# Attention row maxima: two VectorE instructions of 1024 keys in place of four of 512

## The chip, the cores and the metric

The kernel runs on one core of a Trainium2 chip. The metric is device time in microseconds for one execution of the whole program, the median of several runs. The engines named below are TensorE (PE for matmuls, PEld for its weight loads), VectorE (DVE), ScalarE (ACT), GpSimd (POOL) and SyncE (SP), which issues the DMAs. Each engine runs its own list of instructions in order, and semaphores tie the lists together.

## The reference

Four residual layers act on x, 2048 nodes of 256 features, each on a layer norm of x: a graph attention with one head, a mixture of four experts with low-rank adapters, a graph attention with eight heads of 64, and a mixture of eight linear experts. The change is in the third, whose core is:

```python
q = jnp.einsum('nd,hdk->hnk', node_matrix, Wqs)
k = jnp.einsum('nd,hdk->hnk', node_matrix, Wks)
v = jnp.einsum('nd,hdk->hnk', node_matrix, Wvs)
scores = jnp.einsum('hqk,hmk->hqm', q, k) * kd ** (-0.5)
scores = scores + IDENTITY_BIAS * eye - MASK_VAL * (1.0 - adj)
att = jax.nn.softmax(scores, axis=-1)
return jnp.einsum('hqm,hmk,hko->qo', att, v, Wo)
```

For each head, 2048 x 2048 scores get a mask, a softmax along the keys, and a product with the values. The row maximum that the softmax subtracts is what the changed lines compute.

## The kernel before

The eight heads of 2048 query rows are cut into 128 steps (STEPS), each one head and one tile of 128 query rows. Step t goes through the engines like this:

- `row_scores(t, ...)` on TensorE (L639) makes the 2048 scores of each row in four PSUM banks of 512 keys (PS[0] to PS[3]). Each bank takes two matmuls (L654, L655), with values split into a float16 high and low part. In the bank that holds the step's own nodes a third one (L659) adds the identity bias: four steps of every sixteen have it in bank 0, four in bank 1, four in bank 2, four in bank 3. TensorE counts each finished bank in `row_scored`.
- `row_maxima(t)` on VectorE (L1291) reads each bank, adds the mask, writes the sum to PF in on-chip memory and keeps the largest value (L1303). The instruction that reads the accumulator stands in the trace as DVE_READ_ACCUMULATOR2_ANT. Ahead of each there is a one-element memset (L977) that takes the semaphore waits. After it `row_read` is counted up, which frees the bank. A small reduction (L1309) over the partial maxima gives the negated row maximum RNEG.
- `row_exps(t)` on ScalarE (L914) does the exponential and the row sum. `row_high_part` (L922) and GpSimd's `row_parts` (L424, L430) split the first 1152 of the 2048 columns in two float16 parts, which DMAs transpose (L350, L354).
- The other 896 columns are transposed on TensorE two steps later: `row_turned(t)` (L662), seven float32 transposes (L668) into banks 4 and 5. `turned_high(t)` (L931) on ScalarE and `turned_low(t)` (L1313) on VectorE split them into two parts and so empty these banks.
- `row_products(t)` (L671) multiplies with the values four steps later: 48 matmuls of 64 columns (L683), into banks 6 and 7. Every second step VectorE takes the results of two steps (`take_heads`, L1321 and L1324).

The order of the work is written out by hand. TensorE's loop (L690) does in step t: scores of banks 0 and 1, then the transposes of step t-2, then scores of banks 2 and 3, then the products of step t-4. VectorE's loop (L1330) does in step t: `row_maxima(t)`, then `turned_low(t-2)`, and in every second step `take_heads`. ScalarE's loop (L936) does `turned_high(t-2)`, the exponential of t, and the high part of t. In steps 0 to 2 three tiles of the value projection are done beside this (`values_beside`).

Three waits matter. `row_turned(t)` waits for `turn_low` of step t-1, since it writes the banks that `turned_low` reads:

```python
pe.wait_ge(row_exp, t + 1)
if t >= 1:
    pe.wait_ge(turn_low, t)
```

`row_scores` waits in each bank for `row_read`, that is, until VectorE has read the same bank of the step before (L651). And on VectorE each L1303 waits for `row_scored` of its bank (L1301).

Of the kernel before, what the change touches and what calls it, by code (L numbers as in the profile page):

```python
# [10 lines left out]
ALU = mybir.AluOpType  # L11
ACT = mybir.ActivationFunctionType
AX = mybir.AxisListType
# [30 lines left out]
def gnn_moe_program(nc, x, adj, w_gnn0, g_bias, w_ffn0, lora_a, lora_bt, fc2, w_gnn1, wo, w_ffn1, expert_biases, mixer_b, out):  # L44
# [5 lines left out]
    C = 512  # L50
    NCH = N // C
# [14 lines left out]
    with ExitStack() as ctx:  # L66
        def sem(name):
            return ctx.enter_context(nc.semaphore(name))
# [4 lines left out]
        def sb(name, shape, dt=F32):  # L73
            return ctx.enter_context(nc.sbuf_tensor(name, shape, dt))
# [3 lines left out]
        MASK = sb("MASK", [P, NT, N], BF16)  # L78
        arena = sb("arena", [P, 486 * 64])

        def area(kib, words, dt=F32):
            a = arena[:, int(kib * 256):int(kib * 256) + words]
            return a if dt == F32 else a.bitcast(dt)
# [62 lines left out]
        PF = [area(16 + 8 * s, N) for s in range(3)]  # L146
# [39 lines left out]
        RMX = sb("RMX", [P, 2, NCH])  # L186
        RNEG = sb("RNEG", [P, 4])
# [8 lines left out]
        PS = [banks[:, b, :] for b in range(8)]  # L196

        def bank_range(b, cols):
            return banks[:, b:b + 2, :].rearrange("p b n -> p (b n)")[:, 0:cols]
# [30 lines left out]
        row_scored, row_read, row_shift, row_exp = (sem(n) for n in ("row_scored", "row_read", "row_shift", "row_exp"))  # L230
# [218 lines left out]
        def _(pe):  # L449
# [189 lines left out]
            def row_scores(t, chunks):  # L639
                h, i, s, u = t // NT, t % NT, t // NT % 2, t % NT // HT  # L640
                nodes = slice(i % HT * P, (i % HT + 1) * P)
                if i == 0 and chunks[0] == 0:
                    pe.wait_ge(k_in[s], 32 * (h // 2 + 1))
                if t == 0 and chunks[0] == 0:
                    pe.wait_ge(ql_cleared, 2)
                if i % HT == 0 and chunks[0] == 0:
                    pe.wait_ge(q_in[u], 48 * (h + 1))
                for c in chunks:
                    keys = slice(c * C, (c + 1) * C)
                    if t > 0:  # L650
                        pe.wait_ge(row_read, NCH * (t - 1) + c + 1)  # L651
                    else:
                        pe.wait_ge(qk_low[1], NCH * H // 2 - NCH + c + 2)
                    pe.matmul(PS[c][:, :], QD[u][:, nodes], KS[s][:, keys], start=True, stop=False, skip_group_check=True)  # L654
                    last = pe.matmul(PS[c][:, :], QL[u][:, nodes], KS[s][:, keys], start=False, stop=(i // TPC != c),  # L655
                                     skip_group_check=True)
                    if i // TPC == c:
                        d = (i % TPC) * P
                        last = pe.matmul(PS[c][:, d:d + P], eye_a[:, :], eye_b[:, :], start=False, stop=True, skip_group_check=True)  # L659
                    last.then_inc(row_scored, 1)  # L660
# [29 lines left out]
            for t in range(STEPS):  # L690
                row_scores(t, range(0, 2))
                if t >= 2:
                    row_turned(t - 2)
                row_scores(t, range(2, NCH))
                for v in values_beside(t):
                    values(v)
                if t >= LAG:
                    row_products(t - LAG)
# [273 lines left out]
        def _(dve):  # L972
            own = Tally(dve, dve_done)

            def take_waits(n):

                dve.memset(idle_cells[:, n:n + 1], 0.0)  # L977
# [93 lines left out]
            for c in range(0, NCH):  # L1071
                for o in range(KD):
                    cols = bass.ds(c * C, C)
# [3 lines left out]
            for it in range(0, QT):  # L1077
                for r in range(4):
                    s, t = r % 2, 4 * it + r
# [211 lines left out]
            def row_maxima(t):  # L1291
                i = t % NT
                if t == 0:
                    for stored_pair in qk_stored:
                        dve.wait_ge(stored_pair, 32 * H // 4 + 1)
                if t >= 3:
                    dve.wait_ge(row_low, t - 2)
                    dve.wait_ge(turn_psum, t - 2)
                for n in range(NCH):
                    cols = slice(n * C, (n + 1) * C)  # L1300
                    dve.wait_ge(row_scored, NCH * t + n + 1)  # L1301
                    take_waits(n)
                    dve.tensor_tensor_reduce(out=PF[t % 3][:, cols], in0=PS[n][:, :], in1=MASK[:, i, cols],  # L1303
                                             scale=1.0, scalar=-3e38, op0=ALU.add, op1=ALU.max,
                                             accum_out=RMX[:, t % 2, n:n + 1]).then_inc(row_read, 1)
                dve.wait_ge(row_read, NCH * (t + 1))
                if t >= 4:
                    dve.wait_ge(row_exp, t - 3)
                dve.tensor_reduce(RNEG[:, t % 4:t % 4 + 1], RMX[:, t % 2, :], AX.X, ALU.max, negate=True).then_inc(row_shift, 1)  # L1309

            def turned_low(t):
                dve.wait_ge(turn_high, t + 1)
# [17 lines left out]
            for t in range(STEPS):  # L1330
                row_maxima(t)
                if t >= 2:
                    turned_low(t - 2)
                for v in values_beside(t):
                    values_low(v)
                if t >= LAG and (t - LAG) % 2 == 1:
                    take_heads((t - LAG) // 2)
# [73 lines left out]
            for g in range(NCH):  # L1411
                cols = slice(g * C, (g + 1) * C)
# [47 lines left out]
```

## Time and profile before

| | |
|---|---|
| median of 3 runs | 1086.09 us (1085.99 to 1088.2) |
| the profiled execution, own time | 1087.69 us |
| its span, first to last instruction | 1085.9 us |
| mean granted TensorE clock | 0.99 |
| busy: PE, PEld, DVE | 1027.9, 670.9, 847.4 us |
| busy: ACT, POOL | 732.7, 379.3 us |
| L1303, the mask and maximum | 512 instructions, 332.0 us, 687 ns each |
| L1313, the low part of the transposes | 128 instructions, 138.4 us, 1081 ns each |

Busy times are sums over one execution. Engines overlap, so they don't add up to the span. Matmuls are pipelined and their ends are modelled: two matmuls whose starts lie 0.22 us apart are each shown 0.38 us long. On TensorE the distance between starts is therefore the safer reading. Where VectorE's instructions follow each other without a wait, the next one's start likewise lies a little ahead of the end shown for the one before. "issue" as a releaser means that the profile found no instruction that ended the wait.

The 128 attention steps fill the stretch from 390 us to about 935 us, half of the span.

### The profile page before, as it was taken

The page shows a single profiled execution, that of the slowest core. Times are in us where ns is not written, and L with a number is a line of the kernel's source. Part 1 is how long each engine was busy: PE and PEld are TensorE (multiplying, and loading weights), DVE is VectorE, ACT ScalarE, POOL GpSimd, SP SyncE. Part 2 cuts the span into 40 slices and gives each one's busy share as a digit, 9 for nine tenths or more (in the row PEclk, how much of TensorE's full clock was granted, in tenths as well). Part 3 has the DMA queues.
Part 4 walks back from the last instruction along what each step waited for, and adds up shares of the span by engine and source line. Part 5 has one row for each costly group of instructions (what it writes and reads, how often), then busy time and mean ns, then how long its engine had stood idle before and what let it go on. Part 6 is the DMA issues. An engine that isn't in the chain of part 4 may idle for free.

```text
span 1085.9 us, 28553 instructions
## 1 busy us (share of the span) xinstructions
PE 1027.9 (95%) x11238; PEld 670.9 (62%) x11238; DVE 847.4 (78%) x2798; ACT 732.7 (67%) x834; POOL 379.3 (35%) x289
## 2 busy tenths in 40 slices
PE   6989999897989988999999999999999999779998
PEld 3547666673544435777777777777777777765443
DVE  6556566653576558999999999999999999587777
ACT  4565564435555458999999999999999999444000
POOL 1200000000000025666666666666666666200000
PEclk9999999998999999999999999999999999999999
DMA  4098999750001626999999999989999899500000
GB/s 179 9 244 197 209 190 210 117 131 1 1 1 78 227 84 117 163 159 168 164 171 165 161 174 154 183 157 167 170 158 179 158 160 169 140 1 1 24 30 25
DMA packets 389077, 141.11 MB, mean 130 GB/s; under 512 B 373944, under 2 KB 379728, under 8 KB 386640
## 3 DMA queue, kind: packets, MB, share of 16 engines
q1 hardware_dynamic: 388944, 139.29, 67.1%
q8 instruction: 89, 1.46, 0.6%
q14 instruction: 44, 0.36, 0.1%
HBM read 36.48 MB, written 10.49 MB: 43 GB/s over the span
## 4 chain that ended last, share of the span: by engine, by line
PE 56%; DVE 6%; issue 5%; ACT 3%; DMA 0%; POOL 0%; DVEq 0%; POOLq 0%
PE banks L683 14%; PE banks L456 12%; PE banks L668 9%; PE banks L654 9%; PE banks L655 9%; PE banks L724 1%; DVE arena L1313 1%; PE banks L462 1%; ACT arena L914 1%; PE banks L659 1%; DVE RMX L1303 1%; DVE X L1395 1%; DVE arena L1288 1%; PE banks L477 1%; DVE arena L1346 0%
## 5 line engine op out<-in xcount | busy, mean ns | idle before, releaser
L1303 DVE CUSTOM_DVE_ANT_0 arena<-banks,MASK 128x512 f32<-128x512 f32 x512 | 332.0, 687 | 20.5 <-issue 20.5
L430 POOL TENSOR_TENSOR arena<-arena 128x1152 f16<-128x1152 f32 x128 | 305.2, 2384 | 79.8 <-ACT arena L922 79.8
L456 PE MATMUL banks<-arena 128*128 128x512 f16 (+3 forms) x1584 | 311.8, 349 | 10.1 <-DVE arena L1288 5.0
L914 ACT ACTIVATE arena<-arena,RNEG 128x2048 f32<-128x2048 f32 x128 | 256.9, 2007 | 30.1 <-DVE RNEG L1309 30.1
L456 PEld LDWEIGHTS banks<-arena 128*128 128x128 f16 x1584 | 141.5, 98 | 167.9 <-DVE arena L1288 9.5
L683 PEld LDWEIGHTS banks<-arena 128*128 128x128 f16 x6144 | 196.5, 98 | 30.0 <-issue 4.8
L683 PE MATMUL banks<-arena 128*128 128x64 f16 x6144 | 201.4, 194 | 4.0 <-DMA arena<-arena 4.0
L654 PE MATMUL banks<-arena 128*128 128x512 f16 x512 | 194.2, 379 | 0.0
L655 PE MATMUL banks<-arena 128*128 128x512 f16 x512 | 194.0, 379 | 0.0
L1313 DVE TENSOR_TENSOR arena<-banks,arena 128x896 f16<-128x896 f32 x128 | 138.4, 1081 | 5.2 <-ACT arena L931 5.2
L668 PEld LDWEIGHTS banks<-identf,arena 128*128 128x128 f32 x896 | 95.8, 140 | 50.3 <-issue 50.0
L668 PE MATMUL banks<-identf,arena 128*128 128x128 f32 x896 | 122.2, 276 | 2.3 <-DVE arena L1313 2.3
L922 ACT ACTIVATE arena<-arena 128x896 f16<-128x896 f32 x128 | 121.6, 950 | 4.1
L931 ACT ACTIVATE arena<-banks 128x896 f16<-128x896 f32 x128 | 115.2, 900 | 3.1 <-PE banks L668 3.1
L424 POOL CAST arena<-arena 128x256 f16<-128x256 f32 x128 | 50.9, 397 | 169.3 <-ACT arena L914 169.3
L519 PE MATMUL banks<-arena 128*128 128x256 f16 x768 | 89.7, 279 | 6.9 <-DMA arena<-arena 6.9
L519 PEld LDWEIGHTS banks<-arena 128*128 128x128 f16 x768 | 76.4, 100 | 21.3 <-DMA arena<-arena 8.6
L1093 DVE CUSTOM_DVE_ANT_0 arena<-banks,MASK 128x512 f32<-128x512 f32 x64 | 43.5, 686 | 55.0 <-issue 54.2
L1395 DVE SCALAR_TENSOR_TENSOR X<-banks,GW,X 128x256 f32<-128x256 f32 x128 | 61.8, 483 | 18.5 <-PE banks L456 16.0
L827 ACT ACTIVATE arena<-arena,NMX 128x2048 f32<-128x2048 f32 x16 | 32.0, 2001 | 63.6 <-DVE NMX L1099 63.6
L654 PEld LDWEIGHTS banks<-arena 128*128 128x128 f16 x512 | 50.1, 98 | 31.8 <-DVE RMX L1303 0.9
L655 PEld LDWEIGHTS banks<-arena 128*128 128x128 f16 x512 | 50.1, 98 | 24.7
(147 smaller groups left out, 912.2 us busy)
## 6 DMA issues: line engine op xcount, KB each, us to landing
arena<-adj SPq DMA_DIRECT2D x16, 1024.0 KB, 6.9
qk_scratch<-arena SPq DMA_DIRECT2D x16, 512.0 KB, 3.5
arena<-qk_scratch SPq DMA_DIRECT2D x48, 128.0 KB, 3.7
arena<-arena SPq DMA_TRANSPOSE x288, 3.7
arena<-qk_scratch SPq DMA_DIRECT2D x16, 256.0 KB, 4.1
arena<-w_ffn SPq DMA_DIRECT2D x1, 2056.0 KB, 7.8
X<-x SPq DMA_DIRECT2D x2, 1024.0 KB, 7.3
y<-X SPq DMA_DIRECT2D x16, 128.0 KB, 1.7
```

The lines of the kernel that those rows point to most:

```text
L430: nc.gpsimd.tensor_tensor(PNl[t % 3][:, cols], PF[t % 3][:, cols], PNh[t % 3][:, cols], ALU.subtract).then_inc(row_low, 1)
L456: last = pe.matmul(ps, left(a, k), right(b, k), start=(n == 1), stop=(n == 3 * KD), skip_group_check=True)
L519: last = pe.matmul(PS[6 + s][:, 0:D], p[s][:, j * P:(j + 1) * P], v[:, j, :], start=(j == 0 and n == 0), stop=(j == NT - 1 and n == 2), sk ...
L654: pe.matmul(PS[c][:, :], QD[u][:, nodes], KS[s][:, keys], start=True, stop=False, skip_group_check=True)
L655: last = pe.matmul(PS[c][:, :], QL[u][:, nodes], KS[s][:, keys], start=False, stop=(i // TPC != c), skip_group_check=True)
L668: last = pe.transpose(PS[4 + n // TPC][:, q * P:(q + 1) * P], PF[t % 3][:, j * P:(j + 1) * P], identf[:, :])
L683: last = pe.matmul(PS[O_BANKS[t // 2 % 2]][:, r * HD:(r + 1) * HD], p[a][:, j, :], V[:, j, h, d:d + HD], start=(r == 0 and j == 0 and n == ...
L914: act.activation(PF[t % 3], PF[t % 3], ACT.Exp, bias=RNEG[:, t % 4:t % 4 + 1], accum_out=RSUMS[:, t % 8:t % 8 + 1]).then_inc(row_exp, 1)
L922: act.activation(PNh[t % 3][:, 0:cast(t) * P], PF[t % 3][:, 0:cast(t) * P], ACT.Copy).then_inc(row_high, 1)
L931: act.activation(PAh[t % SLOTS][:, turned(t):NT, :], bank_range(4, (NT - turned(t)) * P).rearrange("p (j q) -> p j q", q=P), ACT.Copy).the ...
L1303: dve.tensor_tensor_reduce(out=PF[t % 3][:, cols], in0=PS[n][:, :], in1=MASK[:, i, cols], scale=1.0, scalar=-3e38, op0=ALU.add, op1=ALU.ma ...
L1313: tt(PAl[t % SLOTS][:, turned(t):NT, :], bank_range(4, (NT - turned(t)) * P).rearrange("p (j q) -> p j q", q=P), PAh[t % SLOTS][:, turned( ...
```

## The change

The four instructions of a step that each read one PSUM bank of 512 keys become two that each read two neighbouring banks, 1024 keys. Each waits until both its banks are scored. `row_read` counts two per step in place of four, and TensorE's wait before it writes a bank is changed to match: banks 0 and 1 are both freed by the first instruction, banks 2 and 3 by the second. The small reduction runs over two partial maxima in place of four. The two memsets and two accumulator reads that belonged to the removed instructions go with them.

```diff
@@ row_scores, TensorE
                     if t > 0:
-                        pe.wait_ge(row_read, NCH * (t - 1) + c + 1)
+                        pe.wait_ge(row_read, 2 * (t - 1) + c // 2 + 1)
@@ row_maxima, VectorE
-                for n in range(NCH):
-                    cols = slice(n * C, (n + 1) * C)
-                    dve.wait_ge(row_scored, NCH * t + n + 1)
+                for n in range(2):
+                    cols = slice(2 * n * C, 2 * (n + 1) * C)
+                    dve.wait_ge(row_scored, NCH * t + 2 * n + 2)
                     take_waits(n)
-                    dve.tensor_tensor_reduce(out=PF[t % 3][:, cols], in0=PS[n][:, :], in1=MASK[:, i, cols],
+                    dve.tensor_tensor_reduce(out=PF[t % 3][:, cols], in0=bank_range(2 * n, 2 * C), in1=MASK[:, i, cols],
                                              scale=1.0, scalar=-3e38, op0=ALU.add, op1=ALU.max,
                                              accum_out=RMX[:, t % 2, n:n + 1]).then_inc(row_read, 1)
-                dve.wait_ge(row_read, NCH * (t + 1))
+                dve.wait_ge(row_read, 2 * (t + 1))
                 if t >= 4:
                     dve.wait_ge(row_exp, t - 3)
-                dve.tensor_reduce(RNEG[:, t % 4:t % 4 + 1], RMX[:, t % 2, :], AX.X, ALU.max, negate=True).then_inc(row_shift, 1)
+                dve.tensor_reduce(RNEG[:, t % 4:t % 4 + 1], RMX[:, t % 2, 0:2], AX.X, ALU.max, negate=True).then_inc(row_shift, 1)
```

VectorE's list before, in the middle of the loop, from the instruction of bank 2 to the end of `turned_low`. RMX alone is the accumulator's read; the names in brackets are the semaphores waited for.

```order
L977 MEMSET idle_cells 128x1 [waits row_scored]
L1303 ISA arena,RMX<-banks,MASK 128x512
L1303 ISA RMX 128x1
L977 MEMSET idle_cells 128x1 [waits row_scored]
L1303 ISA arena,RMX<-banks,MASK 128x512
L1303 ISA RMX 128x1
L1309 TENSOR_REDUCE RNEG<-RMX 128x1 [waits row_exp,row_read]
L1313 TENSOR_TENSOR arena<-banks,arena 128x896 [waits turn_high]
```

VectorE's list after the change, a whole step, from one `turned_low` to the next:

```order
L1313 TENSOR_TENSOR arena<-banks,arena 128x896 [waits turn_high]
L977 MEMSET idle_cells 128x1 [waits row_scored,turn_psum,row_low]
L1303 ISA arena,RMX<-banks,MASK 128x1024
L1303 ISA RMX 128x1
L977 MEMSET idle_cells 128x1 [waits row_scored]
L1303 ISA arena,RMX<-banks,MASK 128x1024
L1303 ISA RMX 128x1
L1309 TENSOR_REDUCE RNEG<-RMX 128x1 [waits row_exp,row_read]
L1313 TENSOR_TENSOR arena<-banks,arena 128x896 [waits turn_high]
```

What were two pieces ahead of the reduction, one for bank 2 and one for bank 3, is one, and its wait is for both banks. TensorE's list has the same instructions in the same order as before. Its part around the transposes, before and after alike, where only the numbers waited for on `row_read` differ:

```order
L668 MATMUL banks<-identf,arena 128x128 [waits turn_low,row_exp]
L668 MATMUL banks<-identf,arena 128x128 x6
L654 MATMUL banks<-arena 128x512 [waits row_read]
L655 MATMUL banks<-arena 128x512
L654 MATMUL banks<-arena 128x512 [waits row_read]
L655 MATMUL banks<-arena 128x512
L659 MATMUL banks<-eye_b,eye_a 128x128
L683 MATMUL banks<-arena 128x64 [waits low_in1,high_in1,turn_low]
```

Nothing moved here: the transposes still stand ahead of the scores of banks 2 and 3.

## Rows read from the trace of the kernel before

**Rows 1.** The page: busy time by engine, and the chain that ended last by engine.

```profile
PE 1027.9 (95%) x11238; PEld 670.9 (62%) x11238; DVE 847.4 (78%) x2798; ACT 732.7 (67%) x834; POOL 379.3 (35%) x289
PE 56%; DVE 6%; issue 5%; ACT 3%; DMA 0%; POOL 0%; DVEq 0%; POOLq 0%
```

**Rows 2.** Waits, 440 to 900 us: who waited, total us, times, longest.

```profile
PEld banks L668 <- issue: 43.0, 112, 0.5
ACT arena L914 <- DVE RNEG L1309: 23.8, 112, 0.3
```

**Rows 3.** Timeline, one step: start us, us, engine, line, operation [idle before <-releaser].

```profile
641.90 1.08 DVE L1313 TENSOR_TENSOR arena<-banks,arena 128x896 f16<-128x896 f32 x1
...
642.75 0.38 PE L655 MATMUL banks<-arena 128*128 128x512 f16 x1
...
643.09 0.75 PEld L668 LDWEIGHTS banks<-identf,arena 128*128 128x128 f32 x7 [0.46 <-issue]
643.12 0.95 PE L668 MATMUL banks<-identf,arena 128*128 128x128 f32 x7
...
643.92 0.38 PE L654 MATMUL banks<-arena 128*128 128x512 f16 x1
...
644.61 0.69 DVE L1303 CUSTOM_DVE_ANT_0 arena<-banks,MASK 128x512 f32<-128x512 f32 x1 [0.39 <-issue]
644.62 0.38 PE L655 MATMUL banks<-arena 128*128 128x512 f16 x1
...
644.84 1.56 PE L683 MATMUL banks<-arena 128*128 128x64 f16 x48
...
645.23 0.69 DVE L1303 CUSTOM_DVE_ANT_0 arena<-banks,MASK 128x512 f32<-128x512 f32 x1
...
645.96 0.16 DVE L1309 TENSOR_REDUCE RNEG<-RMX 128x1 f32<-128x4 f32 x1
646.04 1.08 DVE L1313 TENSOR_TENSOR arena<-banks,arena 128x896 f16<-128x896 f32 x1
...
646.23 0.38 PE L654 MATMUL banks<-arena 128*128 128x512 f16 x1
```

**Rows 4.** Timeline, the two steps after it.

```profile
647.26 0.95 PE L668 MATMUL banks<-identf,arena 128*128 128x128 f32 x7
...
647.44 0.69 DVE L1303 CUSTOM_DVE_ANT_0 arena<-banks,MASK 128x512 f32<-128x512 f32 x1
...
650.12 1.08 DVE L1313 TENSOR_TENSOR arena<-banks,arena 128x896 f16<-128x896 f32 x1
...
651.35 0.95 PE L668 MATMUL banks<-identf,arena 128*128 128x128 f32 x7
...
652.78 0.69 DVE L1303 CUSTOM_DVE_ANT_0 arena<-banks,MASK 128x512 f32<-128x512 f32 x1 [0.28 <-issue]
...
653.22 0.90 ACT L931 ACTIVATE arena<-banks 128x896 f16<-128x896 f32 x1
...
654.20 1.08 DVE L1313 TENSOR_TENSOR arena<-banks,arena 128x896 f16<-128x896 f32 x1
```

**Rows 5.** Timeline: the reduction of step 3 and of step 127.

```profile
416.43 0.16 DVE L1309 TENSOR_REDUCE RNEG<-RMX 128x1 f32<-128x4 f32 x1
...
924.49 0.16 DVE L1309 TENSOR_REDUCE RNEG<-RMX 128x1 f32<-128x4 f32 x1
```

**Rows 6.** DVE groups by form: busy us, mean ns of one | idle before.

```profile
L1303 DVE CUSTOM_DVE_ANT_0 arena<-banks,MASK 128x512 f32<-128x512 f32 x512 | 332.0, 687 | 20.5 <-issue 20.5
L1313 DVE TENSOR_TENSOR arena<-banks,arena 128x896 f16<-128x896 f32 x128 | 138.4, 1081 | 5.2 <-ACT arena L931 5.2
...
L1241 DVE SCALAR_TENSOR_TENSOR arena<-arena 128x1024 f16<-128x1024 f32 x3 | 3.7, 1219 | 0.0
```

**Rows 7.** Windows: us, busy by engine (x instructions), PEclk, DMA share, GB/s.

```profile
320.00:330.00 10.00, 8.20 (x44) 5.03 (x45) 9.33 (x34) 3.95 (x8) 1.89 (x2) 1.00 0.01 2
```

## The prediction

> **What bounds the kernel now.** The page comes first. TensorE is busy 95% of the span and the chain that ended last is mostly its own work; VectorE has 78% [rows 1]. Read alone, that says TensorE is the bound and VectorE has room. The waits correct it: in the steady attention loop the weight loads of the transposes, L668, waited 112 times, 43.0 us in all, 0.38 us each, with no releaser named [rows 2]. So I looked at one step in the timeline [rows 3].
>
> The first transpose's weights start loading at 643.09. VectorE's `turned_low` (L1313) ended at 641.90 + 1.08 = 642.98, 0.11 us earlier, and `turn_low` is what the code makes the transposes wait for. Before them the last score matmul started at 642.75; matmuls of 512 columns follow each other at 0.22 us (644.62 to 644.84), so TensorE could have gone on at 642.97, and the transposes started at 643.12. TensorE stands 0.15 us in each step; modelled ends hide that. Without the wait its own step would be: transposes 643.12 to 643.92, 0.80; scores of banks 2 and 3 with the bias matmul to 644.84, 0.92; products to 646.23, 1.39; scores of banks 0 and 1, four times 0.216, 0.87. That is 3.98 us. The measured step is 647.26 - 643.12 = 4.14.
>
> The ring that takes 4.14 us goes through both engines: `turned_low` starts at 641.90; the transposes start 1.22 later; VectorE's instruction on bank 2 starts at 644.61, 1.49 later, after the transposes and that bank's matmuls, and it had waited 0.39 us; bank 3's follows 0.62 later at 645.23; the reduction starts 0.73 after that; the next `turned_low` 0.08 later, at 646.04. 1.22 + 1.49 + 0.62 + 0.73 + 0.08 = 4.14 [rows 3]. Where the bias matmul isn't in bank 2 the second term is 652.78 - 651.35 = 1.43, and the step is 654.20 - 650.12 = 4.08 [rows 4]. Between them lies a step with `take_heads`, in which VectorE comes late to bank 2 and works without a gap; it also takes 650.12 - 646.04 = 4.08 [rows 3, 4]. Over the loop, from step 3 to step 127, the mean is (924.49 - 416.43) / 124 = 4.097 us [rows 5], which is 4.14 in a quarter of the steps and 4.08 in the rest (4.095). So the steady loop is bound by a latency ring in which bank 2 and bank 3 each count, and products and the first two banks are beside it.
>
> **The change part by part.** *Length of the new instruction.* No row shows this operation at 1024. From 512 to 896 columns a two-input instruction reading PSUM grows from 687 to 1081 ns, 1.026 ns a column, so 512 more cost 0.525; a two-input one of 1024 columns from on-chip memory takes 1219 [rows 6]. I take 0.53 more: 1.22 us long. Its follow-up distance grows alike, from 0.62 to 1.15 for a next instruction and from 0.73 to 1.26 for the reduction [rows 3]. From below, it can hardly cost less than the 896-column row, 1.08, which is 0.14 under my value; from above, it should not exceed two of the old, 1.37, 0.15 over it [rows 6].
>
> The Trainium skill ("VectorE: DVE Perf Modes", section on the TRN2 errata) has the length of a float32 two-input instruction as (N + 151)/0.96 ns. By that 1024 columns are 1224 ns, an estimate of the page that would leave the sum as it is.
>
> *Removed work.* From the first bank's start to the reduction VectorE now needs 3 x 0.62 + 0.73 = 2.59 without waits; afterwards 1.15 + 1.26 = 2.41. That is 0.18 us a step of engine time, two starts with their memsets and accumulator reads. Only the half behind the wait lies on the ring: 0.62 + 0.73 = 1.35 becomes 1.26, a gain of 0.09. The half for banks 0 and 1 stays beside it: `take_heads` steps start it 647.44 - 646.04 = 1.40 after `turned_low` [rows 3, 4], it would free VectorE at 2.55, and the other half can't start before 3.09 (next term), so VectorE stands 0.5 us even there.
>
> *Added wait.* The instruction for banks 2 and 3 starts when bank 3 is scored, not bank 2. Bank 3's two matmuls are 2 x 0.216 = 0.43 us. So the ring's second term becomes 1.43 + 0.43 = 1.86, and 1.92 where the bias matmul is in bank 2 or 3. Counted from the start of `turned_low` that is 1.23 + 1.86 = 3.09. Queued behind the waiting instruction are the reduction, for which ScalarE's exponential waits, and `turned_low`, for which TensorE's transposes wait; behind those stand the scores of banks 2 and 3 of the next step, which close the ring. The read of bank 2 used to run beside the matmuls of bank 3; now nothing does.
>
> *The new ring.* 1.23 [rows 4] + 1.86 + 1.26 + 0.08 = 4.43 us with the bias matmul in bank 0 or 1, half of the steps, and 4.49 in the other half: 4.46 mean. Against 4.097 that is +0.36 a step, times 124 steps, +45.0 us. The other way round: +0.43 for bank 3, -0.09 for the merged starts, and +0.06 in the quarter of steps with the bias in bank 3, 0.355.
>
> *What else could bound at 4.46.* TensorE needs 3.98, and stands about 0.5. ScalarE's `turned_high` (L931), for which `turned_low` waits, ends 653.22 + 0.90 = 654.12, 4.00 after the `turned_low` of 650.12 [rows 4]; its order hangs on the reduction, 0.08 ahead of `turned_low`, so it keeps that distance and has 0.46 to spare. Its wait for the row maximum, 0.21 a step now [rows 2], should grow to some 0.6. Freeing banks in pairs costs nothing: TensorE comes back to banks 0 and 1 only after a whole round, and the first half ends well ahead. The exponential moves up to half a microsecond within the step, but the products come four steps later, and each step is longer. The reduction over two values in place of four: nothing, below a hundredth. Cost of both freeing and reduction otherwise: zero within 0.01 us a step.
>
> *Ends of the loop.* Steps 0 to 2 are carried by the value projections; there the 0.18 may show, at most 0.5 us in all, and step 0 starts 0.43 later as it waits for two banks. I take nothing for both, and half a microsecond either way for the tail after step 127.
>
> **Sum.** The profiled execution took 1087.69 us, 1.8 over its span; +45.0 gives 1132.7. It was 1.6 us slower than the median of the runs, 1086.09, so the median comes to 1131.
>
> **What the Trainium skill makes of it.** Two rules pull apart. "Advanced Engine Details and Errata", section The Read-Write Bubble, advises instructions of 512 or 1024 elements, since the bubble between instructions is paid once each. By the trace that is worth 0.18 us a step here, which only the second rival can collect. "Perfetto Trace Analysis", section Optimizing Scalar/DVE Operations, says that where VectorE isn't saturated but causes bubbles on other engines, splitting instructions may finish work sooner. By that the merge goes the wrong way, as the ring has it.
>
> **The rivals.** *TensorE hides it (no change).* The page's chain and 95% speak for it. It needs TensorE's work to fill the step with 0.36 us to spare for the ring. Against it is the 0.11 us between the end of `turned_low` and the weight load, and 0.37 in place of 0.22 us between matmuls [rows 3]. Time: 1086.
>
> *VectorE's throughput is the bound (faster).* If VectorE reached banks 2 and 3 after both are scored, each step would save 0.18: 124 x 0.18 = 22 us, 1064. For it: in `take_heads` steps VectorE works without a gap today. It decides from the point where bank 3 is scored by 2.55 us after the start of `turned_low`; it is 3.09, so 0.54 us are missing, and in the other steps more.
>
> *TensorE's clock gives way (slower still).* TensorE would now stand 0.5 us in each 4.46. In a stretch at 1.2 GHz in place of 2.4 the engine time of transposes and scores on the ring, about 1.7 us, doubles; one step in ten would add 0.17 x 124 = 21 us, 1152. Against it: where TensorE was busy 8.20 of 10 us, less than it will be here, the granted clock was 1.00 [rows 7].
>
> *The wide instruction has another price.* Its two bounds, -0.14 and +0.15 us a step, give 1131 - 17 = 1114 and 1131 + 19 = 1150. This is a spread of the forecast, and no case of its own.
>
> **How the numbers follow.** The forecast 0.85, with its range 1114 to 1150; TensorE hides it 0.04; VectorE throughput 0.05; the clock 0.06. A measurement of this kernel tells 0.2%, about 2 us, from no change. Faster 0.05, same 0.04, slower 0.91. The forecast's own range leaves out some 0.15 and I keep it: 1114 to 1150, centre 1131.
>
> **What would show it.** Right: reductions 4.4 to 4.5 us apart in the steady loop; L1303 at 1.2 us, 256 of them; the second L1303 of a step starting about 1.86 us after the transposes; the weight load of the transposes still 0.11 us after `turned_low`, its wait near 0.8 us; granted clock 1.00. Wrong: L1303 much off 1.22; the second L1303 starting right behind the first, without idle time, which would mean throughput; a step of 4.1 with TensorE's matmuls back to back; or a ScalarE chain that ends after the reduction. A result under 1100 would break the ring as I read it.

## The result and the profile after

The changed kernel took 1129.79 us (median of 4 runs, 1128.87 to 1130.74) against 1086.81 for the kernel before (4 runs, 1085.99 to 1088.2; one more than in the table further up). The ratio is 1.0396, 95% interval 1.0383 to 1.0409: 4% slower, 43 us. The forecast was 1131, range 1114 to 1150.

The page of the changed kernel answers [rows 1]: busy time by engine, and the chain that ended last.

```profile
PE 1030.9 (91%) x11238; PEld 670.5 (59%) x11238; DVE 832.3 (74%) x2030; ACT 732.3 (65%) x834; POOL 378.6 (34%) x289
...
issue 32%; DVE 21%; PE 15%; ACT 3%; POOL 1%; DMA 0%; POOLq 0%; DVEq 0%
```

VectorE does 15 us less than before (847.4), with 768 fewer instructions, and the program takes 41 us more from first to last instruction. The chain, which was 56% TensorE, is now 15% TensorE. The page says after the change what one had to dig for before it: VectorE and waiting are on the path.

The waits from 440 to 900 us, in the changed kernel, answer [rows 2] (total us, times, longest):

```profile
PEld banks L668 <- issue: 76.7, 103, 0.8
DVE arena L1303 <- issue: 64.6, 104, 0.8
...
ACT arena L914 <- DVE RNEG L1309: 59.7, 104, 0.6
PE banks L668 <- DVE arena L1313: 32.7, 103, 0.3
```

The weight load of the transposes waits 76.7 / 103 = 0.74 us a step, 0.38 before. Now the matmul itself waits too, 0.32 us, and the profile names who ends that: L1313, `turned_low`. VectorE's L1303 waits 0.62 us a step, ScalarE's exponential 0.57 (0.21 before).

One step in the changed kernel's timeline, to be held against [rows 3] (start us, us, engine, line, operation [idle before <-releaser]):

```profile
642.76 1.08 DVE L1313 TENSOR_TENSOR arena<-banks,arena 128x896 f16<-128x896 f32 x1
...
643.91 1.23 DVE L1303 CUSTOM_DVE_ANT_0 arena<-banks,MASK 128x1024 f32<-128x1024 f32 x1
643.96 0.75 PEld L668 LDWEIGHTS banks<-identf,arena 128*128 128x128 f32 x7 [0.59 <-issue]
643.99 0.95 PE L668 MATMUL banks<-identf,arena 128*128 128x128 f32 x7 [0.29 <-DVE arena L1313]
...
645.86 1.22 DVE L1303 CUSTOM_DVE_ANT_0 arena<-banks,MASK 128x1024 f32<-128x1024 f32 x1 [0.71 <-issue]
645.87 0.90 ACT L931 ACTIVATE arena<-banks 128x896 f16<-128x896 f32 x1
...
647.12 0.15 DVE L1309 TENSOR_REDUCE RNEG<-RMX 128x1 f32<-128x2 f32 x1
647.19 1.08 DVE L1313 TENSOR_TENSOR arena<-banks,arena 128x896 f16<-128x896 f32 x1
...
648.42 0.95 PE L668 MATMUL banks<-identf,arena 128*128 128x128 f32 x7 [0.34 <-DVE arena L1313]
648.59 1.22 DVE L1303 CUSTOM_DVE_ANT_0 arena<-banks,MASK 128x1024 f32<-128x1024 f32 x1
...
650.34 1.22 DVE L1303 CUSTOM_DVE_ANT_0 arena<-banks,MASK 128x1024 f32<-128x1024 f32 x1 [0.52 <-issue]
...
651.67 1.08 DVE L1313 TENSOR_TENSOR arena<-banks,arena 128x896 f16<-128x896 f32 x1
```

The ring can be read off: 642.76 to 643.99, 1.23; to the second L1303, 1.87; to the reduction, 1.26; to the next `turned_low`, 0.07; together 4.43. The next step has the bias matmul in bank 2 and takes 651.67 - 647.19 = 4.48. VectorE stands 0.71 us before the instruction of banks 2 and 3, and 0.52 in the step with `take_heads`. The transposes' weights load 643.96 - (642.76 + 1.08) = 0.12 us after `turned_low`. ScalarE's `turned_high` (L931) ends at 645.87 + 0.90 = 646.77, 0.42 ahead of the `turned_low` that waits for it, so that chain is not the ring here.

The reductions of step 3 and step 127 in the changed kernel, as in [rows 5]:

```profile
415.64 0.15 DVE L1309 TENSOR_REDUCE RNEG<-RMX 128x1 f32<-128x2 f32 x1
...
968.04 0.15 DVE L1309 TENSOR_REDUCE RNEG<-RMX 128x1 f32<-128x2 f32 x1
```

(968.04 - 415.64) / 124 = 4.455 us a step against 4.097. That is +44.3 us over the loop. Outside it the profiled execution was quicker than that of before: 0.8 us up to step 3, and 2.4 after step 127 (161.4 before, 1127.0 - 968.04 = 159.0 after). So the spans differ by 41.1. The first instruction that the change touches, in the kernel before and in the changed one:

```profile
390.12 0.69 DVE L1303 CUSTOM_DVE_ANT_0 arena<-banks,MASK 128x512 f32<-128x512 f32 x1
```
```profile
389.85 1.22 DVE L1303 CUSTOM_DVE_ANT_0 arena<-banks,MASK 128x1024 f32<-128x1024 f32 x1
```

So 0.27 of the 0.8 us stood ahead of any changed instruction, and 0.52 came in steps 0 to 2. Most of the 2.4 has nothing to do with the change either. Ten microseconds at the same place of the last layer, in the kernel before (first row) and the changed one (second), with the granted clock in the column that follows the five engines:

```profile
998.00:1008.00 10.00, 8.27 (x34) 3.80 (x35) 6.42 (x13) 1.19 (x2) 0.00 (x0) 0.83 0.01 2
```
```profile
1041.00:1051.00 10.00, 8.45 (x43) 4.19 (x44) 6.87 (x14) 1.19 (x2) 0.00 (x0) 1.00 0.07 23
```

In the execution before, the granted clock was 0.83 on average, so for a part of the stretch it was at the lower of its two levels, 1.2 in place of 2.4 GHz. A group of 24 matmuls in the chain that ended last took 6.71 us in place of 5.19 (start us, us, what):

```profile
999.64 6.71 PE banks L456 x24
```
```profile
1042.29 5.19 PE banks L456 x24
```

That explains 1.5 us. TensorE had done the same in both executions: it stood 2.09 us and made eight transposes just before. Why the clock fell in only one of them stays open.

### The profile page after: what moved, and what is told of

The parts are those of the page before. It is cut to its first block, busy times and chain, and to the rows that moved or that the text cites. A ratio compares the mean times of both kernels' runs of the same rounds, so it can differ in the third digit from the quotient of the medians.

```text
span 1127.0 us, 27785 instructions
## 1 busy us (share of the span) xinstructions
PE 1030.9 (91%) x11238; PEld 670.5 (59%) x11238; DVE 832.3 (74%) x2030; ACT 732.3 (65%) x834; POOL 378.6 (34%) x289
## 4 chain that ended last, share of the span: by engine, by line
issue 32%; DVE 21%; PE 15%; ACT 3%; POOL 1%; DMA 0%; POOLq 0%; DVEq 0%
PE banks L456 11%; DVE arena L1303 7%; DVE arena L1313 5%; DVE RMX L1303 2%; DVE RNEG L1309 1%; PE banks L724 1%; DVE idle_cells L977 1%; DVE RINV L1321 1%; ACT arena L914 1%; PE banks L462 1%; POOL arena L430 1%; ACT arena L922 1%; DVE X L1395 1%; DVE arena L1288 1%; PE banks L477 0%
## 5 line engine op out<-in xcount | busy, mean ns | idle before, releaser
L1303 DVE CUSTOM_DVE_ANT_0 arena<-banks,MASK 128x1024 f32<-128x1024 f32 x256 | 312.3, 1221 | 77.4 <-issue 77.4
L1313 DVE TENSOR_TENSOR arena<-banks,arena 128x896 f16<-128x896 f32 x128 | 138.4, 1082 | 4.8 <-ACT arena L931 4.8
L931 ACT ACTIVATE arena<-banks 128x896 f16<-128x896 f32 x128 | 115.0, 899 | 3.1 <-PE banks L668 3.1
L1093 DVE CUSTOM_DVE_ANT_0 arena<-banks,MASK 128x512 f32<-128x512 f32 x64 | 43.5, 686 | 54.9 <-issue 54.1
```

The lines of the kernel that those rows point to most:

```text
L931: act.activation(PAh[t % SLOTS][:, turned(t):NT, :], bank_range(4, (NT - turned(t)) * P).rearrange("p (j q) -> p j q", q=P), ACT.Copy).the ...
L1303: dve.tensor_tensor_reduce(out=PF[t % 3][:, cols], in0=bank_range(2 * n, 2 * C), in1=MASK[:, i, cols], scale=1.0, scalar=-3e38, op0=ALU.ad ...
L1313: tt(PAl[t % SLOTS][:, turned(t):NT, :], bank_range(4, (NT - turned(t)) * P).rearrange("p (j q) -> p j q", q=P), PAh[t % SLOTS][:, turned( ...
```

## The experiments

Each has a run of the kernel before on the same chip beside it. Steps are means from the reduction of step 3 to that of step 127.

| kernel | time, us | ratio to before, 95% interval | us a step |
|---|---|---|---|
| four, bank 2 waits for bank 3 | 1141.53 | 1.0483 to 1.0514 | 4.54 |
| banks 0 and 1 merged | 1086.56 | 0.9989 to 1.0007 | 4.11 |
| banks 2 and 3 merged | 1129.41 | 1.0372 to 1.0403 | 4.47 |
| a third of the products left out | 1084.69 | 0.9969 to 0.9989 | 4.10 |
| changed, with spare work | 1130.11 | 1.0392 to 1.0427 | 4.46 |
| before, with spare work | 1107.32 | 1.0178 to 1.0214 | 4.25 |
| transposes last, four | 1080.64 | 0.9921 to 0.9964 | 4.05 |
| transposes last, two | 1068.78 | 0.9816 to 0.9850 | 3.97 |

**The wait alone.** Nothing merged, only the later start:

```diff
-                    dve.wait_ge(row_scored, NCH * t + n + 1)
+                    dve.wait_ge(row_scored, NCH * t + (n + 1 if n < 2 else NCH))
```

> The kernel before with four instructions of 512 keys, but the one of bank 2 waits until bank 3 is scored too; nothing is merged. Ring theory: the ring's second term grows by bank 3's two matmuls, 0.43 us, and nothing is given back, so a step is 1.23 + 1.86 + 0.62 + 0.73 + 0.08 = 4.52 us, 4.58 with the bias matmul in bank 2 or 3, mean 4.55 against 4.097: +56 us, about 1143, slower than the merged kernel (1130) by the two starts' 0.09 us a step. Rival, the cost lies in the wide instruction itself (its length or its two banks) and not in the wait: then this kernel stays near 1087. Rival, VectorE's throughput: near 1087 too.

1141.53 us. The wait costs 4.544 - 4.097 = 0.447 us a step; merging takes 0.089 of it back (4.455). Its timeline on VectorE around the wait:

```profile
641.99 0.69 DVE L1303 CUSTOM_DVE_ANT_0 arena<-banks,MASK 128x512 f32<-128x512 f32 x1 [0.77 <-issue]
...
642.61 0.69 DVE L1303 CUSTOM_DVE_ANT_0 arena<-banks,MASK 128x512 f32<-128x512 f32 x1
...
643.34 0.16 DVE L1309 TENSOR_REDUCE RNEG<-RMX 128x1 f32<-128x4 f32 x1
```

From the first start to the reduction it is 1.35 us with two instructions, and 1.26 in the changed kernel with one. That settles that the wide instruction is the cheaper one, and that the loss is the wait.

**One half merged at a time.** Banks 0 and 1 by one instruction, 2 and 3 by two; then the reverse. The loop over groups, with `row_read` counted three a step:

```diff
-                        pe.wait_ge(row_read, NCH * (t - 1) + c + 1)
+                        pe.wait_ge(row_read, 3 * (t - 1) + (1, 1, 2, 3)[c])
...
-                for n in range(NCH):
-                    cols = slice(n * C, (n + 1) * C)
-                    dve.wait_ge(row_scored, NCH * t + n + 1)
+                for n, (b, end) in enumerate(((0, 2), (2, 3), (3, 4))):
+                    cols = slice(b * C, end * C)
+                    dve.wait_ge(row_scored, NCH * t + end)
```

> Banks 0 and 1 read by one instruction of 1024 keys, banks 2 and 3 by two of 512 as before. Ring theory: the merged half lies beside the ring, and the ring is what it was, 4.08 us and 4.14 with the bias in bank 2; in the steps with take_heads VectorE's own chain gets 0.09 us of slack but the ring through TensorE is then 4.08 too. Time within 2 us of the kernel before, 1087, and VectorE busy about 8 us less. Rival, a wide instruction over two banks is what costs: half of the 43 us, about 1108. Rival, VectorE's throughput bounds: 0.09 x 124 = 11 us faster, 1076.

> Banks 0 and 1 by two instructions of 512 keys, banks 2 and 3 by one of 1024. Ring theory: this half is all of the change's cost; a step is 4.43 or 4.49 us as in the changed kernel, and the time is that of the changed kernel, 1130 within 2 us. Two instructions for banks 0 and 1 end at 1.40 + 1.24 = 2.64 us after the start of turned_low, still ahead of 3.09. Rival, wide instructions cost each: about 1108.

1086.56 and 1129.41 us. The first half merged changes nothing (0.9998, interval 0.9989 to 1.0007), although VectorE's busy time fell to 844.0 from 847.4. I had expected a fall of some 8 us. The mask instructions alone did take 8.2 us less, 167.1 + 156.7 against 332.0; they overlap with their neighbours, and why the engine's total moved by only 3.4 was not taken apart. The second half merged is the whole loss. In its own rows the step is (967.57 - 413.83) / 124 = 4.47.

**Less work for TensorE.** In the kernel before, the third of the three products with the values is dropped, so the result leaves out the low part of the probabilities (the flag for the last matmul of the group moves with it):

```diff
-                    for n, (p, d) in enumerate(((PAh, 0), (PAh, HD), (PAl, 0))):
+                    for n, (p, d) in enumerate(((PAh, 0), (PAh, HD))):
```

> The kernel before with 32 in place of 48 matmuls in the product with the values: the low part of the probabilities is left out there. It takes about a third of 1.39, 0.46 us a step, from TensorE and touches nothing on the ring. Ring theory: the step stays at 4.10 us and the time falls by 1 to 3 us only, at the two ends of the loop: about 1085. Rival, TensorE is the bound (the page's reading, 95% busy, chain all TensorE): -0.46 x 124 = -57 us, about 1030. In between, if the step were bound by TensorE's 3.98 plus fixed gaps.

1084.69 us. TensorE's busy time fell by 57 us, to 971.0, and the time by 0.2%. The 0.46 us a step that were taken away turned up as waiting (waits from 440 to 900 us of that kernel):

```profile
PEld banks L668 <- issue: 96.3, 113, 0.9
...
PE banks L668 <- DVE arena L1313: 48.2, 113, 0.5
```

96.3 / 113 = 0.85 us against 0.38 before. A TensorE that is 95% busy and fills the chain on the page was not the bound.

**Spare work for VectorE.** One instruction that nobody needs, in the changed kernel between its two, in the kernel before between those of bank 1 and bank 2, with `n == 1` (the added lines move the numbers: L1304 here is L1303, L1312 is L1309, L1316 is L1313):

```diff
+                    if n == 0:
+                        tt(spare[:, :], X[:, 0, :], X[:, 0, :], ALU.add)
```

> The changed kernel with one VectorE instruction that nobody needs (x + x over 256 columns into a spare area) between the two of 1024 keys, 128 in all. By the 512-column distance of 0.62 us less 256 columns it takes about 0.35 us of VectorE. Ring theory: in steps with take_heads it ends 1.40 + 1.15 + 0.35 = 2.90 us after the start of turned_low, ahead of bank 3's 3.09, in the others earlier: it costs nothing, 1130 within 2 us. Rival, VectorE's throughput bounds the changed kernel: +0.35 x 124 = 43 us, 1173.

> The kernel before with the same spare VectorE instruction between those of bank 1 and bank 2. Ring theory: in steps without take_heads it ends 1.06 + 1.24 + 0.35 = 2.65 us after turned_low's start, just as bank 2 is scored at 2.66, and costs nothing; in steps with take_heads it ends at 2.99, and the step grows from 4.08 to 4.42 (from 4.14 with the bias in bank 2). Mean +0.16 us a step: +20 us, about 1107. Rival, VectorE has room everywhere (78% busy): 1087. Rival, VectorE bounds every step: +43, 1130.

1130.11 and 1107.32 us. The same instruction is free in the changed kernel and costs 21.6 us in the other. The changed kernel's timeline with it, on VectorE:

```profile
641.07 0.47 DVE L1308 TENSOR_TENSOR spare<-X 128x256 f32<-128x256 f32 x1
641.61 1.22 DVE L1304 CUSTOM_DVE_ANT_0 arena<-banks,MASK 128x1024 f32<-128x1024 f32 x1
...
642.87 0.15 DVE L1312 TENSOR_REDUCE RNEG<-RMX 128x1 f32<-128x2 f32 x1
```

And in the kernel before, a step with `take_heads` and the next one without:

```profile
641.19 1.08 DVE L1316 TENSOR_TENSOR arena<-banks,arena 128x896 f16<-128x896 f32 x1
...
643.82 0.42 DVE L1308 TENSOR_TENSOR spare<-X 128x256 f32<-128x256 f32 x1
644.17 0.69 DVE L1304 CUSTOM_DVE_ANT_0 arena<-banks,MASK 128x512 f32<-128x512 f32 x1
...
645.59 1.08 DVE L1316 TENSOR_TENSOR arena<-banks,arena 128x896 f16<-128x896 f32 x1
...
649.73 1.08 DVE L1316 TENSOR_TENSOR arena<-banks,arena 128x896 f16<-128x896 f32 x1
```

The step with `take_heads` went to 645.59 - 641.19 = 4.40 (4.42 worked out), the other stayed at 4.14. So in every second step of the kernel before, VectorE's own chain was as long as the ring; in the changed kernel it never is.

**The ring taken apart.** If the loss is the wait inside the ring, then the merge should pay once the ring is gone. TensorE's loop with the transposes behind all four banks:

```diff
                 row_scores(t, range(0, 2))
-                if t >= 2:
-                    row_turned(t - 2)
                 row_scores(t, range(2, NCH))
+                if t >= 2:
+                    row_turned(t - 2)
```

> The kernel before with TensorE's transposes of step t-2 moved behind the scores of banks 2 and 3; four instructions of 512 keys. Ring theory: the scores no longer stand behind turned_low, so the ring of 4.10 is gone. Next is TensorE's own 3.98 us, or a ring over two steps through ScalarE: turned_low to bank 0 1.40 (with take_heads), to the reduction 2.60, to the exponential 0.19, to turned_high 2.98, to turned_low 0.92, 8.09 us for two steps, 4.05 each. So 4.05 x 124, 6 us faster than before: about 1081. Rival, the order makes no difference, since TensorE has the same work and is the bound: 1087. Rival, the transposes come later and with them the low parts and products, which stall: slower than 1087.

> The changed kernel (two instructions of 1024 keys) with TensorE's transposes moved behind the scores of banks 2 and 3. Ring theory: the wait for bank 3 is off the ring, and the merge's 0.18 us a step of VectorE's time is all that stays of it: the two-step ring is 8.09 - 0.18 = 7.91, 3.96 a step, under TensorE's 3.98. So 3.98 a step: 0.48 x 124 = 59 us faster than the changed kernel and 14 faster than before, about 1072, and 8 us faster than the same order with four instructions. Rival, the wide instruction's late start still holds up something else (the exponential, whose input comes later): 1085 or more. Rival, wide instructions are dear in themselves: slower than the same order with four.

1080.64 us with four instructions and 1068.78 with two. The second takes 1.7% less than the kernel before (0.9833, interval 0.9816 to 0.9850) and, by the medians, 5.4% less than the changed one. The steps are (916.85 - 414.10) / 124 = 4.054 and (905.43 - 413.71) / 124 = 3.965, where 4.05 and 3.98 were worked out. In this order the merge is worth 0.09 us a step, and 11.9 us between the medians, where 8 were expected. Waits from 440 to 900 us, four instructions and then two:

```profile
PEld banks L668 <- issue: 32.6, 99, 0.4
ACT arena L914 <- DVE RNEG L1309: 26.0, 57, 0.5
DVE arena L1313 <- ACT arena L931: 15.9, 56, 0.3
```
```profile
DVE arena L1313 <- ACT arena L931: 21.1, 51, 0.5
ACT arena L914 <- DVE RNEG L1309: 15.0, 54, 0.4
PEld banks L668 <- issue: 7.8, 33, 0.3
```

`turned_low` no longer holds up TensorE much: 7.8 us in place of 43.0. With four instructions ScalarE and VectorE wait for each other in turn, each in about every second step, which is the ring over two steps of the expectation: in the middle of that loop its reductions follow each other by 3.67 and 4.44 us in turn, 8.11 for two steps where 8.09 was worked out. With two, TensorE goes on without a gap in most steps. From its timeline:

```profile
640.16 0.38 PE L654 MATMUL banks<-arena 128*128 128x512 f16 x1
...
641.94 0.94 PE L668 MATMUL banks<-identf,arena 128*128 128x128 f32 x7
...
642.55 1.22 DVE L1303 CUSTOM_DVE_ANT_0 arena<-banks,MASK 128x1024 f32<-128x1024 f32 x1
...
642.71 1.56 PE L683 MATMUL banks<-arena 128*128 128x64 f16 x48
...
644.11 0.38 PE L654 MATMUL banks<-arena 128*128 128x512 f16 x1
```

Eight score matmuls and the bias 1.78, transposes 0.77, products 1.40: 3.95 us from scores to scores. Of the 3 us by which this run beat its expectation of 1072, the step explains (3.98 - 3.965) x 124 = 1.9. Whether TensorE alone bounds this version, or the two-step ring of 3.96 as well, was not tried; they lie too close to be told apart by the step.

## Why the prediction was right

*The bound.* The reading that TensorE was not the bound in spite of its 95% and of the chain on the page rested on 0.15 us between matmuls and a fixed 0.11 us behind `turned_low`. Taking a third of the products away bore it out: 57 us of work less, 0.2% of time.

*The added wait.* Sized at +0.43, plus 0.06 in a quarter of the steps, so 0.445; alone on the chip it was 0.447. The second term of the ring was to be 1.86, the timeline has 1.87.

*The merge.* Sized at -0.09 on the ring; measured -0.089. The wide instruction was taken as 1.22 us between bounds of 1.08 and 1.37, and is 1.221, by the page of the changed kernel, where the 512-column row of [rows 6] was 687 ns:

```profile
L1303 DVE CUSTOM_DVE_ANT_0 arena<-banks,MASK 128x1024 f32<-128x1024 f32 x256 | 312.3, 1221 | 77.4 <-issue 77.4
```

By the formula of the Trainium skill ("VectorE: DVE Perf Modes", TRN2 errata) it was 1224, and the trace agrees. Reading two banks in one instruction shows no price of its own: 1221 ns, beside 1219 for the other operation on 1024 columns from on-chip memory [rows 6].

*The sum.* 4.46 us a step and +45.0 us; measured 4.455 and +44.3. The term that missed is what lies outside the loop. The profiled execution was forecast at 1132.7 and took 1128.87; about 0.7 us of this came in the loop and 3.2 outside it, in stretches that the prediction had set to nothing, with at most 0.5 in steps 0 to 2 and half a microsecond either way for the tail. Steps 0 to 2 gave 0.5. That step 0 would start 0.43 later was wrong: its banks were scored before VectorE came to them, and its first L1303 started with no idle time. The tail was 2.4 us shorter, 1.5 of it the clock in the last layer, which no reading of the change could give. So it is partly luck that the median came within 1.2 us of the forecast: the kernel before was profiled in an execution above its median (1087.69 against 1086.09), the changed one in an execution below it (1128.87 against 1129.79). From median to median the change cost 43.0 us, 2 less than the sum.

*The cover.* "VectorE stands 0.5 us even there" was the claim that no throughput was at stake. It stood 0.46 and 0.52 us in steps with `take_heads`, and the spare instruction was free. ScalarE's wait for the maximum was to grow to some 0.6 us and is 0.57; the weight load's wait was to be near 0.8 and is 0.74. `turned_high` was to have 0.46 to spare and has 0.42.

*The rivals.* TensorE hiding it and VectorE's throughput both fell with these runs. The clock was 1.00 in the loop of the changed kernel from 440 to 900 us, though TensorE was busy for 427.29 of these 460 us, against 459.97 before:

```profile
440.00:900.00 460.00, 427.29 (x6608) 305.79 (x6607) 388.39 (x932) 397.62 (x416) 286.39 (x207) 1.00 0.85 153
```

Of the two rules of the Trainium skill, the one in "Perfetto Trace Analysis", section Optimizing Scalar/DVE Operations, was the one that counted in this order of work: an instruction split finer lets the other engine go on sooner. The one in "Advanced Engine Details and Errata", section The Read-Write Bubble, counted as soon as the ring was gone: 4.054 to 3.965 us a step.

## What to carry to other kernels

Before merging instructions that consume another engine's pieces, follow the ring: merging takes away a start (0.09 us here) and adds the time in which the last piece is made (0.43 us), and on a ring between two engines that difference is paid in every step, as long as the last piece is what the consumer waits for. A busy share of 95% and a chain full of matmuls don't show that TensorE is the bound; the start-to-start distance at the instruction that waits does, and taking work away from the busy engine tests it. When a merge loses to a wait, look for the order that takes the wait off the ring: moving one call behind another made the same merge part of the fastest version here.

## What the runs showed of the hardware

The seven transposes took 0.80 us when their weights could only be loaded after a wait (643.12 to 643.92, [rows 3]) and 0.77 when the loads ran ahead (641.94 to 642.71). I had taken 0.80 for TensorE's own speed, which made its step 3.98 in place of 3.95. And the granted clock dipped in the last layer in one execution and not in another of nearly the same program, for 1.5 us: differences of that size between single profiled executions are no evidence on a change.
